# Attention of a fused hybrid layer: where the denominators are spread, which engine inverts them, and how the output bias is added

## Chip, cores, metric

One core of one Trainium2 chip runs the whole program. The metric is device time in microseconds (us). Engines are called PE (TensorE; PEld its weight loads), DVE (VectorE), ACT (ScalarE), POOL (GpSimd) and SP (SyncE, which issues most DMAs).

## Reference

Eight sequences of 512 tokens, width 128, pass through four stages: a selective state-space block, a mixture of experts, a sparse attention, and the same mixture of experts again. Each stage adds to the residual. Only the attention is touched:

```python
qkv = _layernorm(x) @ w_qkv + b_qkv            # 16 heads of 8 channels
scores = einsum('bhid,bhjd->bhij', q, k) * 8 ** -0.5
scores = where((j % 32 == 0) | (abs(i - j) <= 64), scores, -inf)
out = einsum('bhij,bhjd->bhid', softmax(scores), v)
x = x + out.transpose(0, 2, 1, 3).reshape(b, n, 128) @ w_out + b_out
```

## The kernel before

Every engine has its own instruction stream, written by hand and tied to the others by semaphores. In the attention stage the unit of work is a batch b (512 tokens, 16 heads in four groups of four), and all engines step through b = 0 to 7. `att_step(b)` on PE is: `att_heads(b)`, `att_scores(b+1)`, `att_max(b+1)`, `att_spread(b, 1)`, `att_project(b+2)`, `att_out(b)`. Steps 2 and 3 are a hardware loop. Steps 0, 1 and 5 carry extra DVE work for the neighbouring stages, and step 6 has no projection; the heads of batch 7 follow step 6 and run into the next stage.

- **Heads** (`att_heads`). For each group of heads PE makes the far scores (every 32nd key, bank1, L1566 and L1570) and ACT exponentiates them (L1104). For each head PE makes the near scores (L1582, L1589) in one of two PSUM tiles `score` and ACT exponentiates them into `pt` (L1106). Then PE multiplies with the values into bank6 or bank7 (L1604, L1613). Each head's values carry a column of ones, so that the ninth row of a head's 16 rows is its denominator. After groups 1 and 3 ACT copies the sums into `ots[q]` (L1093), q = 0 and 1.
- **Spread** (`att_spread(b, q)`, L1645). A matmul with the constant `den_pick` copies each head's denominator over its 16 rows, into bank0. DVE inverts it into `otn[q]` (L2191) and multiplies with `ots[q]` (L2193): `att_normalise`. For q=0 this lies inside the heads; for q=1 it lies behind `att_max`, and waits until ACT has read the maxima out of bank0 (L1080).
- **Scores and maxima** of the next batch (the maxima pass). 64 small matmuls put the far scores into bank0 and bank1 (L1519), reduced by DVE (L2171). Then come 16 units, four query tiles of four groups each: PE makes a unit (L1537, L1543) in one of the two `score` tiles, and DVE reduces it (L2177). PE may start a unit only when DVE has reduced the one two before. DVE ends with the negated maxima `mxn` (L2187).
- **Stacking the maxima**. `att_max` transposes `mxn` into bank0 (L1552), ACT and POOL split it into three bf16 parts (L1080, L1083, L812, L1085, L815), and SP writes these with six small DMAs as extra rows of the queries `qs` (L599). `att_heads` of that batch waits for all six (`a_ml`, L1620) before its first matmul.
- **Projection** of batch b+2 (L1492, L1498, L1502), read by DVE (L2156 to L2145).
- **Output** (`att_out`). For each of four token tiles: a matmul of one row (`ones_row` by `bo_row`, L1650) lays down the bias, and two matmuls with `wo_sb` add the products (L1653). It waits for `otn` of q=1 (`a_on`). DVE adds the result to X (L2198).

On DVE a step is: optional work, `att_normalise(b, 0)`, optional work, `att_maxima(b+1)`, `att_normalise(b, 1)`, `att_inputs(b+2)`, `att_residual(b)`. The optional work that lies between `att_normalise(b, 0)` and the maxima is, in step 0, five rounds of adding expert outputs to X (`moe_finish`, L2013); in steps 1 and 5, a reciprocal and 16 normalisations (L1780, L1790).

Of the kernel before, what the change touches and what calls it, by code (L numbers as in the profile page):

```python
# [5 lines left out]
def hybrid_layer_kernel(nc, x, w_in, b_in, w_gate, b_gate, conv_w, conv_b, a_log, d_skip, w_delta,  # L6
# [28 lines left out]
    B, L, D = x.shape  # L35
# [60 lines left out]
    with ctx:  # L96
# [143 lines left out]
        bo_row = tmp("bo_row", [1, D])  # L240
# [140 lines left out]
        a_rd = sem("a_rd")  # L381
        a_on = sem("a_on")
# [7 lines left out]
        def _(sp):  # L390
# [153 lines left out]
            def attention_loads():  # L544

                bv = b_qkv[2 * D:]
                loads = [(wqkv_sb[:, :], w_qkv), (bo_row[:, :], att_b_out.rearrange("(a n) -> a n", a=1)),
# [14 lines left out]
                for e in range(2):  # L562
                    for r in range(R):
                        at = 32 * r + VA * e
                        sp.dma_start(wo_sb[at:at + DH, :, :], wo[e, r]).then_inc(a_wo, 16)

# [71 lines left out]
        def _(pool):  # L638
# [158 lines left out]
            if "att" in stages:  # L797
# [23 lines left out]
                pool.wait_ge(a_w, 16 * 10)  # L821
# [20 lines left out]
        def _(act):  # L842
# [232 lines left out]
            def att_split_max(b, p, k):  # L1075
# [4 lines left out]
                nc.scalar.activation(m_f, bank[0][0:NH, :], ACT.Copy).then_inc(a_ma, 1)  # L1080
# [6 lines left out]
            def att_exps(b, p, at_head=None, slots=pt):  # L1087
# [7 lines left out]
                for h_ in range(NH):  # L1095
# [13 lines left out]
                    if h_ == 2 * R + 1:  # L1109
                        sums(0)  # L1110
                sums(1)

            for k, stage in enumerate(stages):
# [31 lines left out]
                else:  # L1145
# [5 lines left out]
                    def att_step(b, p, i, more=True, at_head=None, turn=None):  # L1151

                        att_exps(b, p, at_head)
                        if turn:
                            turn()
                        if more:
                            att_xt(b + 2, p)
                        att_split_max(b + 1, 1 - p, i)
# [18 lines left out]
        def _(pe):  # L1177
# [279 lines left out]
            def att_project_first(part):  # L1457
# [3 lines left out]
                if part == 0:  # L1461
                    pe.wait_ge(a_w, 16 * 10)
# [43 lines left out]
            def att_scores(b, p, k, between=None):  # L1506
# [17 lines left out]
                for qt in range(TB):  # L1524
                    if between and qt == 1:
                        between()
                    lo, hi = reach[qt]
# [20 lines left out]
            def att_max(b, p):  # L1548

                pe.wait_ge(a_mn, b + 1)  # L1550
                for qt in range(TB):
                    mm = nc.tensor.transpose(bank[0][0:NH, ts(qt, P)], mxn[:, qt, :, :].rearrange("p z m -> p (z m)"), ident[:, :])  # L1552
# [80 lines left out]
            def att_spread(b, q, last, n_bank=0):  # L1633
# [7 lines left out]
                elif not last:  # L1641
                    pe.wait_ge(a_ma, 3 * (b + 1) + 1)
# [4 lines left out]
            def att_out(b, n_bank=0):  # L1647
                pe.wait_ge(a_on, PAIRS * (b + 1))
                for t in range(TB):
                    nc.tensor.matmul(bank[n_bank][:, ts(t, P)], ones_row[:, :], bo_row[:, :], start=True, stop=False,  # L1650
                                     skip_group_check=True)
                    for q in range(PAIRS):
                        mm = nc.tensor.matmul(bank[n_bank][:, ts(t, P)], otn[:, q, ts(t, P)], wo_sb[:, q, :], start=False,  # L1653
# [3 lines left out]
            def att_step(b, p, k, project=True, between=None, counts=None):  # L1657
# [4 lines left out]
                att_spread(b, 1, False)  # L1662
# [7 lines left out]
            for k, stage in enumerate(stages):  # L1670
# [48 lines left out]
                else:  # L1719
                    pe.wait_ge(a_wo, 16 * 2 * R)  # L1720
# [4 lines left out]
                    pe.wait_ge(a_w, 16 * 10)  # L1725
# [29 lines left out]
        def _(dve):  # L1755
# [433 lines left out]
            def att_normalise(b, g, n_bank=0):  # L2189
                dve.wait_ge(a_dn, PAIRS * b + g + 1)  # L2190
                vec.reciprocal(otn[:, g, :], bank[n_bank][:, :]).then_inc(a_rd, 1)  # L2191
                dve.wait_ge(a_rd, PAIRS * b + g + 1)
# [158 lines left out]
```

## Time and profile before

| | us |
|---|---|
| three runs | 1725.77, 1732.41, 1729.81 (median 1729.81) |
| the profiled execution, its time | 1729.76 |
| its span | 1727.9 |
| PE busy | 1477.8 (86%) |
| DVE busy | 1018.6 (59%) |
| ACT busy | 729.0 (42%) |
| mean granted clock of PE | 0.928 |

The attention stage proper lies from about 887 to 1427 us of the span. Times in the trace are counted from the start of the span. A timeline row gives the start, the length, the engine, the line and the tiles; merged instructions carry a count, and a bracket tells how long the engine was idle before it and what ended that. The granted clock is 1.0 at 2.4 GHz and 0.5 at 1.2 GHz. Busy time of an engine that nobody waits for costs nothing.

### The profile page before, as it was taken

Reading aid. Unit: us, or ns where it says so; the run is one execution under the profiler, and the core shown is the slowest. Engines: PE = TensorE matmul, PEld = TensorE weight load, DVE = VectorE, ACT = ScalarE, POOL = GpSimd, SP = SyncE. Lnnn points to the kernel's source line nnn. Section 1 sums busy time; section 2 is a strip of 40 time slices with the busy share of each in tenths; the row PEclk is TensorE's granted clock in tenths of the full one; section 3 lists DMA queues with packets and bytes.
Section 4 is the critical chain, followed back from the end, with each engine's and each line's share of the span. In section 5 each row is a group of like instructions: output and inputs, shape, how many; then the busy total and the mean of one; then the engine's idle time right before and its main releaser. Section 6 shows DMA issues by size and latency. Waiting matters only on the chain. (4 is left out here: it accounts for less than half of the span.)

```text
span 1727.9 us, 24548 instructions
## 1 busy us (share of the span) xinstructions
PE 1477.8 (86%) x7732; PEld 765.1 (44%) x7757; DVE 1018.6 (59%) x1711; ACT 729.0 (42%) x1158; POOL 701.5 (41%) x492
## 2 busy tenths in 40 slices
PE   5888988988756599969987899899898798998995
PEld 2333433433332366646643334334343245665664
DVE  6999999999978333225452854643646614432443
ACT  4556655664622244324524244234233244443442
POOL 4678778768637306460025101101102420161752
PEclk8999999999978699989997999999998879999998
DMA  6223122212710212131323032032022020122233
GB/s 175 100 77 117 74 74 74 74 53 89 123 49 24 85 34 84 46 95 42 70 55 89 2 56 53 6 56 57 20 37 59 29 72 22 42 85 39 69 82 96
DMA packets 110133, 111.76 MB, mean 65 GB/s; under 512 B 28130, under 2 KB 100964, under 8 KB 105428
## 3 DMA queue, kind: packets, MB, share of 16 engines
q1 hardware_dynamic: 101620, 93.12, 20.5%
q0 software_dynamic: 8416, 17.38, 3.3%
q8 instruction: 56, 0.92, 0.2%
q14 instruction: 41, 0.34, 0.1%
HBM read 77.48 MB, written 32.59 MB: 64 GB/s over the span
## 5 line engine op out<-in xcount | busy, mean ns | idle before, releaser
L699 POOL TENSOR_TENSOR dbu<-u,wd_sb 128x1024 f32<-128x1024 f32 x128 | 300.4, 2352 | 113.3 <-DVE h L1883 110.1
L2057 DVE TENSOR_TENSOR hid<-sg,score 128x512 f32<-128x512 f32 x156 | 107.1, 687 | 285.6 <-PE score L1395 276.5
L1337 PE MATMUL score<-hc,ident 128*128 128x512 f32 x512 | 256.5, 625 | 5.3 <-DVE gated L1860 5.3
L1883 DVE TENSOR_TENSOR_SCAN h<-bank,dbu 128x512 f32<-128x512 f32 x176 | 209.1, 1210 | 24.1 <-ACT bank L1004 12.1
L1004 ACT ACTIVATE bank<-dt,a_neg 128x512 f32<-128x512 f32 x176 | 120.4, 687 | 171.0 <-DVE h L1883 161.4
L1412 PEld LDWEIGHTS bank<-wd_sb,hidT 128*128 128x128 f32 x1248 | 152.9, 193 | 48.5 <-issue 48.1
L1412 PE MATMUL bank<-wd_sb,hidT 128*128 x1248 | 166.8, 277 | 3.9 <-ACT hidT L1035 3.3
L1035 ACT ACTIVATE hidT<-score 128x512 f32<-128x512 f32 x156 | 93.0, 596 | 181.4 <-PE score L1403 180.0
L1395 PE MATMUL bank<-wg_sb,xgT 128*128 x312 | 167.6, 620 | 2.0 <-ACT xgT L1021 2.0
L2191 DVE RECIPROCAL otn<-bank 128x512 f32<-128x512 f32 x16 | 53.7, 3358 | 188.6 <-PE bank L1645 188.6
L1395 PE MATMUL score<-wu_sb,xgT 128*128 x312 | 163.0, 604 | 0.0
L1853 DVE TENSOR_TENSOR hc<-h,score 128x1024 f32<-128x1024 f32 x128 | 153.0, 1195 | 0.5 <-PE score L1328 0.5
L722 POOL DMA_INDIRECT sorted_x<-xna_late,row x64 | 62.0, 969 | 200.3 <-DVE expert L2001 181.4
L2177 DVE TENSOR_REDUCE mxw<-score 128x4 f32<-128x768 f32 (+1 forms) x128 | 131.6, 1084 | 14.7 <-PE score L1543 12.0
L1337 PEld LDWEIGHTS score<-hc,ident 128*128 128x128 f32 x512 | 101.7, 200 | 86.9 <-issue 81.4
L812 POOL TENSOR_TENSOR qk_r<-qk_r,m_p 16x512 f32<-16x512 f32 x8 | 9.1, 1143 | 319.7 <-ACT m_p L1083 319.7
L1328 PE MATMUL score<-bc,pick 96*128 96x512 bf16 x128 | 51.2, 400 | 84.3 <-DVE hc L1853 83.4
L774 POOL DMA_INDIRECT xnT<-sorted_y,row x80 | 76.0, 950 | 95.4 <-DMA sorted_y<-y_sb 71.8
L1028 ACT ACTIVATE sg<-bank 128x512 f32<-128x512 f32 x156 | 93.1, 597 | 49.0 <-PE bank L1395 48.9
L1403 PE MATMUL score<-ident,hid 128*128 128x128 f32 x624 | 98.7, 282 | 15.2 <-DVE hid L2057 14.7
L1883 DVE TENSOR_TENSOR_SCAN h<-score,dbu 128x512 f32<-128x512 f32 x80 | 96.8, 1210 | 5.3 <-POOL dbu L699 1.4
L1537 PE MATMUL score<-consts_b,identb 128*128 128x512 bf16 x256 | 79.0, 391 | 23.0 <-DVE mxw L2177 22.8
(256 smaller groups left out, 2233.3 us busy)
## 6 DMA issues: line engine op xcount, KB each, us to landing
wd_sb<-b_rows SPq DMA_DIRECT2D x32, 1024.0 KB, 4.7
xg<-sorted_x SPq DMA_DIRECT2D x156, 64.0 KB
sorted_y<-y_sb SPq DMA_DIRECT2D x117, 64.0 KB, 1.6
qk_parts<-qk_p SPq DMA_DIRECT2D x8, 768.0 KB, 3.8
qs<-qk_parts SPq DMA_DIRECT2D x96, 64.0 KB
ks<-qk_parts SPq DMA_DIRECT2D x96, 64.0 KB
wd_sb<-in_L_ffn_Wdown_dram SPq DMA_DIRECT2D x2, 2048.0 KB, 9.9
sorted_x<-zeros SPq DMA_DIRECT2D x1, 2574.0 KB, 28.0
```

Source lines behind the costliest of these rows:

```text
L699: nc.gpsimd.tensor_tensor(dbu[:, n % 2, :, :], u[:, p, :, :], b_sb[:, n % (2 * QUAD), None, :].to_broadcast([P, J, L]), ALU.mult).then_inc ...
L1004: nc.scalar.activation(decay[i % DECAYS][:, :], dt[:, p, j, :], ACT.Exp, scale=a_neg[:, j, n:n + 1]).then_inc(s_da, 1)
L1028: nc.scalar.activation(sg[:, p, :], bank[p][:, :], ACT.Silu).then_inc(s_sg, 1)
L1035: nc.scalar.activation(hidT[:, p, :, :], bank[4][:, :].rearrange("p (c n) -> p c n", c=HC), ACT.Copy).then_inc(s_ht, 1)
L1337: mm = nc.tensor.matmul(bank_y[j][:, :], ident[:, :], hc[:, q, j, :], start=(n == 0), stop=(n == NS - 1))
L1395: nc.tensor.matmul(out[:, None, :], xgT[:, p, :], w[:, ds(e, 1), :], start=True, stop=True).then_inc(done, 1)
L1403: mm = nc.tensor.transpose(bank[4][:, ts(ch, P)], hid[:, p, ts(ch, P)], ident[:, :])
L1412: mm = nc.tensor.matmul(bank[6][:, None, 0:P], hidT[:, p, ch, :], wd_sb[:, ds(e, 1), ch, :], start=(ch == 0), stop=(ch == HC - 1))
L1853: vec.tensor_tensor(hc[:, q, :, :], h[:, q, :, :], bank_c[:, None, :].to_broadcast([P, J, L]), ALU.mult).then_inc(s_hc, 1)
L1883: vec.tensor_tensor_scan(h[:, n % 2, j, :], decay[(J * n + j) % DECAYS][:, :], dbu[:, n % 2, j, :], 0.0, ALU.mult, ALU.add).then_inc(s_h, 1)
L2057: vec.tensor_tensor(hid[:, p, :], sg[:, p, :], bank[2 + p][:, :], ALU.mult).then_inc(s_hd, 1)
L2177: vec.tensor_reduce(mxw[:, qt, :, 2 * g:2 * g + 2], score[(G * qt + g) % 2][:, :, lo:hi].rearrange("p (z m) k -> p z m k", z=2), AX.X, ALU ...
```

## The change

The spread of q=1 is taken out of the tail of the step and put on PE ahead of the ninth of the 16 units of the next batch's maxima pass. It no longer waits for ACT's read of the maxima, which now go through bank1, but for DVE's reduction of bank0. The 14 reciprocals of batches 0 to 6 become two ACT instructions each, a logarithm from PSUM and an exponential of its negative. The first pair of a step stands behind the last exponential of the heads and ahead of the copy `ots[1]`; the second stands behind `att_xt`, ahead of `att_split_max`. DVE keeps the multiplication, at its old place in its order. Batch 7 keeps DVE's reciprocals. The bias is loaded as row 8 of `wo_sb` for q=0, where `otn` holds a denominator times its own inverse, and the 32 bias matmuls go.

```diff
@@ att_reciprocal, att_exps on ACT @@
-            def att_exps(b, p, at_head=None, slots=pt):
+            def att_reciprocal(b, q):
+                act.wait_ge(a_dn, PAIRS * b + q + 1)
+                nc.scalar.activation(otn[:, q, :], bank[0][:, :], ACT.Ln).then_inc(a_rd, 1)
+                act.wait_ge(a_rd, PAIRS * b + q + 1)
+                nc.scalar.activation(otn[:, q, :], otn[:, q, :], ACT.Exp, scale=-1.0).then_inc(a_rx, 1)
+
+            def att_exps(b, p, at_head=None, slots=pt, more_heads=False):
...
                     if h_ == 2 * R + 1:
                         sums(0)
+                if more_heads:
+                    att_reciprocal(b, 0)
                 sums(1)
...
-                        att_exps(b, p, at_head)
+                        att_exps(b, p, at_head, more_heads=True)
                         if turn:
                             turn()
                         if more:
                             att_xt(b + 2, p)
+                        att_reciprocal(b, 1)
                         att_split_max(b + 1, 1 - p, i)
@@ att_split_max on ACT, att_max on PE: bank[0] becomes bank[1] @@
-                nc.scalar.activation(m_f, bank[0][0:NH, :], ACT.Copy).then_inc(a_ma, 1)
+                nc.scalar.activation(m_f, bank[1][0:NH, :], ACT.Copy).then_inc(a_ma, 1)
@@ att_scores, att_spread, att_out, att_step on PE @@
                     if between and qt == 1:
                         between()
+                    if qt == 2 and not (isinstance(b, int) and b == 0):
+                        att_spread(b - 1, 1, False)
...
                 elif not last:
-                    pe.wait_ge(a_ma, 3 * (b + 1) + 1)
+                    pe.wait_ge(a_ms, 2 * (b + 2))
...
-                    nc.tensor.matmul(bank[n_bank][:, ts(t, P)], ones_row[:, :], bo_row[:, :], start=True, stop=False,
-                                     skip_group_check=True)
                     for q in range(PAIRS):
-                        mm = nc.tensor.matmul(bank[n_bank][:, ts(t, P)], otn[:, q, ts(t, P)], wo_sb[:, q, :], start=False,
+                        mm = nc.tensor.matmul(bank[n_bank][:, ts(t, P)], otn[:, q, ts(t, P)], wo_sb[:, q, :], start=(q == 0),
                                               stop=(q == PAIRS - 1), skip_group_check=True)
...
-                att_spread(b, 1, False)
@@ att_normalise on DVE @@
-                dve.wait_ge(a_dn, PAIRS * b + g + 1)
-                vec.reciprocal(otn[:, g, :], bank[n_bank][:, :]).then_inc(a_rd, 1)
-                dve.wait_ge(a_rd, PAIRS * b + g + 1)
+                if isinstance(b, int) and b == B - 1:
+                    dve.wait_ge(a_dn, PAIRS * b + g + 1)
+                    vec.reciprocal(otn[:, g, :], bank[n_bank][:, :]).then_inc(a_rd, 1)
+                    dve.wait_ge(a_rd, PAIRS * b + g + 1)
+                else:
+                    dve.wait_ge(a_rx, PAIRS * b + g + 1)
                 vec.tensor_tensor(otn[:, g, :], ots[:, g, :], otn[:, g, :], ALU.mult).then_inc(a_on, 1)
@@ SP @@
+                sp.dma_start(wo_sb[DH:DH + 1, 0, :], att_b_out.rearrange("(a n) -> a n", a=1)).then_inc(a_wo, 16)
```

The rest of the diff removes `bo_row` and its load, adds the semaphore `a_rx`, and adjusts three counts of loads.

PE's order at the end of step 1, from the last unit of the maxima pass to the output of batch 1. Before:

```order
L1543 MATMUL score<-ks,qs 128x192 x4
L1552 MATMUL bank<-ident,mxn 16x128 x4
L1645 MATMUL bank<-ots,zeros 128x512
L1492 MATMUL bank<-xt,wqkv_sb 128x512 x2
L1498 MATMUL score<-wqkv_sb,xt 128x128 x4
L1502 MATMUL score<-wqkv_sb,xt 16x32 x4
L1650 MATMUL bank<-bo_row,ones_row 128x128
L1653 MATMUL bank<-wo_sb,otn 128x128 x2
```

and now, first the end of the second query tile of the maxima pass with the spread behind it, then the tail:

```order
L1550 MATMUL score<-consts_b,identb 128x512 x2
L1556 MATMUL score<-ks,qs 128x256 x4
L1658 MATMUL bank<-ots,zeros 128x512
L1550 MATMUL score<-consts_b,identb 128x512 x2
L1556 MATMUL score<-ks,qs 128x256 x4
```

```order
L1565 MATMUL bank<-ident,mxn 16x128 x4
L1503 MATMUL bank<-xt,wqkv_sb 128x512 x2
L1509 MATMUL score<-wqkv_sb,xt 128x128 x4
L1513 MATMUL score<-wqkv_sb,xt 16x32 x4
L1664 MATMUL bank<-wo_sb,otn 128x128 x8
L1744 UNCONDITIONAL_BRANCH
L1579 MATMUL bank<-consts_b,identb 128x512
L1583 MATMUL bank<-qs,ks 16x512 x4
```

The spread (L1645, now L1658) moved from behind the transposes (L1552, now L1565) to ahead of the ninth unit (L1550, L1556) of the pass, and the output's eight matmuls (L1664) stand together, ahead of the first matmuls of the heads (L1579, L1583).

ACT's order in step 0, from the exponentials of the last group of heads to the read of the transposed maxima. Before:

```order
L1104 ACTIVATE pts<-bank 128x512
L1106 ACTIVATE wd_sb<-score 128x896 x4
L1093 ACTIVATE ots<-bank 128x512
L1073 ACTIVATE xt<-xnT 128x512
L1080 ACTIVATE qk_r<-bank 16x512
```

and now:

```order
L1112 ACTIVATE pts<-bank 128x512
L1114 ACTIVATE wd_sb<-score 128x896 x4
L1091 ACTIVATE otn<-bank 128x512
L1093 ACTIVATE otn<-otn 128x512
L1101 ACTIVATE ots<-bank 128x512
L1075 ACTIVATE xt<-xnT 128x512
L1091 ACTIVATE otn<-bank 128x512
L1093 ACTIVATE otn<-otn 128x512
L1082 ACTIVATE qk_r<-bank 16x512
```

Lines 1091 and 1093 are the new logarithm and exponential. The first pair stands behind the last exponential of the heads.

DVE keeps its order: in step 0 the multiplication (L2193, now L2206) still has five rounds of expert additions and then the maxima behind it.

## Rows read from the trace of the kernel before

**Rows 1.** Page, parts 1 and 5: busy us (share) of each engine; the reciprocals' group.
```profile
PE 1477.8 (86%) x7732; PEld 765.1 (44%) x7757; DVE 1018.6 (59%) x1711; ACT 729.0 (42%) x1158; POOL 701.5 (41%) x492
...
L2191 DVE RECIPROCAL otn<-bank 128x512 f32<-128x512 f32 x16 | 53.7, 3358 | 188.6 <-PE bank L1645 188.6
```

**Rows 2.** Timeline, step b=2, tail: start us, us, engine, instruction, [idle <- releaser].
```profile
1087.32 0.60 ACT L1093 ACTIVATE ots<-bank 128x512 f32<-128x512 f32 x1 [1.84 <-PE bank L1613]
1106.85 0.20 DVE L2187 TENSOR_SCALAR mxn<-mxs 128x64 f32<-128x64 f32 x1
1107.74 0.59 ACT L1080 ACTIVATE qk_r<-bank 16x512 f32<-16x512 f32 x1 [19.30 <-PE bank L1552]
1108.47 1.76 PE L1645 MATMUL bank<-ots,zeros 128*128 128x512 f32 x2 [0.77 <-ACT qk_r L1080]
1112.12 4.06 SPq L599 DMA_DIRECT2D qs<-m_p  x6
1114.41 0.48 PE L1650 MATMUL bank<-bo_row,ones_row 1*128 1x128 f32 x2 [0.31 <-DVE otn L2193]
1114.82 0.71 PE L1653 MATMUL bank<-wo_sb,otn 128*128 128x128 f32 x4
1118.42 0.10 PEld L1566 LDWEIGHTS bank<-consts_b,identb 128*128 128x128 bf16 x1
```

**Rows 3.** Timeline, before the heads of batch 0: the stacking DMAs, the waiting matmul.
```profile
914.56 4.19 SPq L599 DMA_DIRECT2D qs<-m_p  x6
920.64 0.62 PE L1570 MATMUL bank<-qs,ks 51*16 51x512 bf16 x4 [8.17 <-DMA qs<-m_p]
```

**Rows 4.** Stretches: length, PE, PEld, DVE, ACT, POOL busy, granted clock, DMA share, GB/s.
```profile
914.56:919.75 5.19, 0.00 (x0) 0.00 (x0) 5.12 (x7) 1.06 (x1) 3.90 (x2) 0.80 0.04 10
1112.12:1117.50 5.38, 5.07 (x36) 3.68 (x34) 5.12 (x14) 1.06 (x1) 0.66 (x1) 0.99 0.05 11
```

**Rows 5.** Timeline, maxima pass of step b=2: one unit on PE, twelve reductions on DVE.
```profile
1098.22 0.60 PE L1537 MATMUL score<-consts_b,identb 128*128 128x512 bf16 x2 [0.20 <-DVE mxw L2177]
1098.76 0.39 PE L1543 MATMUL score<-ks,qs 48*128 48x256 bf16 x4
1093.55 13.01 DVE L2177 TENSOR_REDUCE mxw<-score 128x4 f32<-128x1024 f32 x12 [0.17 <-PE score L1543]
```

**Rows 6.** Timeline, step b=0, then b=1: last exponentials, and what DVE does meanwhile.
```profile
955.29 1.94 ACT L1106 ACTIVATE wd_sb<-score 128x896 f32<-128x896 f32 x2 [2.81 <-PE score L1589]
952.96 0.61 DVE L2013 SCALAR_TENSOR_TENSOR X<-xnT,pick_w,X 128x128 f32<-128x128 f32 x2
960.18 1.29 DVE L2171 TENSOR_REDUCE mxs<-bank 128x32 f32<-128x512 f32 x2 [1.26 <-PE bank L1519]
...
1018.38 1.94 ACT L1106 ACTIVATE wd_sb<-score 128x896 f32<-128x896 f32 x2 [2.81 <-PE score L1589]
1016.04 0.25 DVE L1780 RECIPROCAL rstd<-std 128x16 f32<-128x16 f32 x1
1023.26 1.29 DVE L2171 TENSOR_REDUCE mxs<-bank 128x32 f32<-128x512 f32 x2 [2.75 <-PE bank L1519]
```

**Rows 7.** Stretches, columns as in 4: idle PE ahead of heads 0, 6 and 7.
```profile
912.50:917.50 5.00, 0.00 (x0) 0.00 (x0) 4.89 (x15) 2.24 (x3) 3.42 (x3) 1.00 0.03 7
1309.25:1310.60 1.35, 0.00 (x0) 0.00 (x0) 1.31 (x3) 0.00 (x0) 0.00 (x0) 1.00 0.03 6
1375.80:1380.00 4.20, 0.02 (x2) 0.01 (x1) 4.05 (x2) 0.37 (x1) 3.10 (x3) 0.50 0.06 20
```

**Rows 8.** Stretches: first matmul to first spread of heads 0, 2, 6 and 7.
```profile
920.09:947.79 27.70, 26.90 (x153) 9.51 (x155) 1.63 (x6) 12.36 (x15) 15.24 (x17) 0.67 0.53 125
1118.42:1138.38 19.96, 19.47 (x156) 7.92 (x156) 0.69 (x1) 13.09 (x16) 2.67 (x2) 1.00 0.45 89
1315.44:1340.91 25.47, 24.86 (x160) 9.47 (x161) 12.41 (x39) 13.29 (x17) 8.45 (x8) 0.77 0.51 109
1387.14:1415.19 28.05, 27.44 (x156) 9.55 (x157) 0.69 (x1) 12.37 (x15) 8.06 (x9) 0.67 0.14 51
```

More of the change, by code:

```diff
@@ L239, in hybrid_layer_kernel @@
         wo_sb = tmp("wo_sb", [P, PAIRS, D])
-        bo_row = tmp("bo_row", [1, D])
         bqk_sb = tmp("bqk_sb", [P, 2])
@@ L381, in hybrid_layer_kernel @@
         a_rd = sem("a_rd")
+        a_rx = sem("a_rx")
         a_on = sem("a_on")
@@ L546, in attention_loads @@
                 bv = b_qkv[2 * D:]
-                loads = [(wqkv_sb[:, :], w_qkv), (bo_row[:, :], att_b_out.rearrange("(a n) -> a n", a=1)),
+                loads = [(wqkv_sb[:, :], w_qkv),
                          (bqk_sb[:, :], b_qkv[0:2 * D].rearrange("(c p) -> p c", p=P)),
@@ L819, in att_next @@
                     att_split_max(b, p)
-                pool.wait_ge(a_w, 16 * 10)
+                pool.wait_ge(a_w, 16 * 9)
                 nc.gpsimd.tensor_copy(consts_b[:, :], consts_f).then_inc(a_cst, 1)
@@ L1461, in att_project_first @@
                 if part == 0:
-                    pe.wait_ge(a_w, 16 * 10)
+                    pe.wait_ge(a_w, 16 * 9)
                     pe.wait_ge(a_cst, 7 + 2 * R)
@@ L1551, in att_max @@
                 for qt in range(TB):
-                    mm = nc.tensor.transpose(bank[0][0:NH, ts(qt, P)], mxn[:, qt, :, :].rearrange("p z m -> p (z m)"), ident[:, :])
+                    mm = nc.tensor.transpose(bank[1][0:NH, ts(qt, P)], mxn[:, qt, :, :].rearrange("p z m -> p (z m)"), ident[:, :])
                 mm.then_inc(a_mt, 1)
@@ L1719, in _ @@
                 else:
-                    pe.wait_ge(a_wo, 16 * 2 * R)
+                    pe.wait_ge(a_wo, 16 * (2 * R + 1))
                     pe.wait_ge(s_cst, 9)
@@ L1724, in _ @@
                     att_project(1, 1)
-                    pe.wait_ge(a_w, 16 * 10)
+                    pe.wait_ge(a_w, 16 * 9)
                     att_step(0, 0, 0)
```

## Prediction

> **What bounds the kernel now.** The page comes first: PE is busy 86% of the span, DVE 59%, and the 16 reciprocals that the change is about hold DVE for 53.7 us, 3.36 us each [rows 1]. That says nothing yet of what they cost, since DVE has idle time, so the next view is the timeline of one step of the attention stage, and in it the waits. An undisturbed step (b=2) has three parts: heads, where PE works nearly without a break until ACT's copy at 1087.32; the maxima pass of the next batch to 1107.05, paced by DVE's reductions; and a tail of 11.4 us until the next heads start at 1118.42 [rows 2].
>
> In the pass the reader is to see who waits: PE starts a unit 0.20 us after it could have, released by DVE, and twelve reductions run back to back in 13.0 us (1.08 us each, 1.14 us for the wide ones) [rows 5]. DVE is the bound there, PE next, by a fifth of a microsecond per unit.
>
> In the tail two chains run side by side. One is PE's own: transposes, a wait for ACT's read, the spread, projection, output, next heads. The other goes from ACT's read of the maxima at 1107.74 through POOL to six DMAs, whose issue begins at 1112.12 [rows 2], and the heads wait for all six. In batch 0, where PE had nothing left to do, this chain was the one waited for: issue at 914.56, last bytes by 919.75, PE released at 920.09, so 5.53 us from first issue to release [rows 3, 4]. In step b=2 the bytes flow from 1112.12 to about 1117.50 [rows 4]. Adding 5.53 us to 1112.12 gives 1117.65, only 0.8 us before PE starts the heads anyway. This is the number that decides how much a shorter tail can give.
>
> **The change, part by part.** The profiled execution took 1729.76 us (1.86 us more than its span), which is the median of the three runs (1729.81) for all purposes, so sums against it need no correction.
>
> *Shorter tail.* Out of PE's tail go the wait for ACT's read and the spread (ACT's read begins at 1107.74, the spread at 1108.47, and it takes PE about 1 us at full clock), and the bias matmuls, 0.42 us for each of four token tiles, from 1114.41 to 1114.82 [rows 2], 1.7 us in all. Also the reciprocal stops holding the output back. PE's chain thus ends 3 us or more sooner. But the heads can't start before the DMAs land, and nothing in that chain gets shorter. I take first issue plus 5.53 us as the new start in every step. Read in all steps as for b=2 here, from issue and start, this gives 1.4, 1.1, 0.8, 1.1, 1.1 and 1.0 us for steps 0 to 5. Step 6 has no projection, PE stood idle for 4.2 us up to 1380.0 for the reciprocal [rows 7], and its heads started at 1387.14 [rows 8]; it gives 4.2 us. Sum: **-10.7 us**. The bounds are 0 (the DMAs land later than in batch 0) and -25 (they never bind).
>
> *Spread inside the pass.* Seven spreads, ahead of the ninth unit. PE needs some 0.95 us for one and has the slack of 0.20 us, plus the 0.15 us by which a unit is ready before DVE takes it: a unit lasts 1.14 us, and PE's part, 0.54 us from 1098.22 to 1098.76 and then 0.39 us, 0.93 us [rows 5]. The remainder, 0.6 us, stalls DVE once in each pass: **+4.2 us**. Bounds: 0, if DVE's lag covers it, and 7.7 at 1.1 us each.
>
> *The first pair on ACT.* It runs behind the last exponential of the heads, where ACT was idle for 1.84 us ahead of its copy at 1087.32 [rows 2]. One pass of ACT over 512 columns takes 0.59 to 0.60 us [rows 2], so the pair takes 1.25 us with its own wait, fits, and DVE's multiplication of 0.69 us ends before the far scores are there. In steps 2, 3, 4 and 6 it costs nothing; the cover is PE's last value matmuls. The inverse of q=0, however, now exists only at the end of the heads, where DVE had it in their middle. In step 0 DVE's remaining expert additions stand behind the multiplication: 5.95 us from 952.96, after which DVE was idle for 1.26 us until the far scores were there, and began at 960.18 [rows 6]. Now the last exponential ends at 957.23 (955.29 plus 1.94), the pair at 958.5, the multiplication at 959.2, the additions at 965.1: the maxima begin 5.0 us later. In step 1 the last exponential ends at 1020.32, the multiplication at 1022.25, and 4.47 us of normalisation (16 of them and a small reciprocal, from 1016.04) end at 1026.7 instead of before 1023.26 [rows 6]: 3.5 us. Step 5 carries the same work at the same places: 3.5 us. DVE is the bound in the pass, so all of it counts: **+12.0 us**. PE has only two tiles to fill and stands idle for 4 to 5 us meanwhile; for clock lost to that I add **+2 us** (bounds 0 and 5, two to four units at half clock in each of the three).
>
> *The second pair on ACT* lies in the pass, where ACT waited some 20 us for the transposes. Cover: the rest of the pass. The change's order on ACT has as many table loads as before, 24, so logarithm and exponential share one. If the spread came too late the multiplication and the output would wait; it has eight units, 8 us, to spare.
>
> *Clock of the heads.* This is the largest term. PE's new idle time lies directly ahead of the heads: the output ends some 2 to 4 us before the DMAs land. The trace has three such places. Ahead of heads 0 PE was idle for over 5 us, ahead of the output of step 5 for 1.35 us, ahead of that of step 6 for 4.2 us [rows 7]. In all three the granted clock stood at 0.5, the 1.2 GHz level, when the heads began, and stayed there well into them: from first matmul to first spread they took 27.70, 25.47 and 28.05 us at a mean clock of 0.67, 0.77 and 0.67, against 19.96 us at 1.00 for heads 2 [rows 8]. So such heads cost 5.5 to 8.1 us. In the other steps the clock also fell at the end of the pass, but PE's unbroken tail brought it back before the heads. With the gap moved behind the output I expect a low start in four of the five batches 1 to 5, at 6 us each, where the gap is shorter than the longest above: **+24 us**. Batches 6 and 7 pay already. Bounds: 0 and 40.
>
> The Trainium skill, "TensorE: Matmul & The Clock Gate", in the section on why this matters for kernels, asks for no idle gaps of PE between bursts of matmuls, since the clock is then taken down and only sustained work gives it back; this speaks against a change that leaves PE idle there, and the trace agrees, with 27.70 us against 19.96 us [rows 8].
>
> *Last output.* That of batch 7 stands in the next stage, where PE is the bound: four bias parts of 0.42 us, **-1.7 us**. The load of the bias in another place costs nothing; it is one small DMA among nine, tens of microseconds ahead.
>
> Sum: -10.7 + 4.2 + 12.0 + 2 + 24 - 1.7 = +29.8, so **1759 us** (1729.76 + 29.8 = 1759.6, rounded down), 1.7% slower.
>
> **Rivals.**
> *The clock holds.* The gap is too short to bring the clock down. Then the sum is without 24 and 2: +3.8, 1733.5 us, no change. For it: in step b=2 the clock survived the shorter idle time within the pass. Against it: 1.35 us were enough in step 5, though sparse matmuls followed. Chance 0.15.
> *The tail was the bound all along.* If the six DMAs land earlier than in batch 0 (the queues are quieter), the heads start as soon as PE is ready, 3.5 us earlier in six steps and 8 in the seventh, 29 us, with no gap and no clock loss: -29 + 4.2 + 12.0 - 1.7 = -14.5, 1715 us, faster. It decides from a landing of less than about 4 us after first issue. Against it: bytes still flow at 1117.5, 5.4 us after the first issue [rows 4], and issuing alone takes 4.06 us [rows 2]. Chance 0.05.
> *Every heads phase falls and stays low longer.* Five times 8.1 us and spreads at their upper bound: +29.8 + 16.5 + 3.5 = +49.8, near 1780 us. Chance 0.08.
> The forecast as such keeps 0.72.
>
> **How the numbers follow.** The range leaves out the faster rival and most of the two slowest: from 1733 us, where the clock holds, to 1774 us, the forecast with 7 us per low start in all five batches and the spreads at 1 us. About 0.5%, 8.6 us, is what a measurement of this kernel can tell from no change, so faster is below 1721 and slower above 1738.5. Faster: 0.06. Same: the first rival and the lower edge of the forecast, 0.17. Slower: the rest of the forecast and the slowest case, 0.77.
>
> **What would show it.** In the profile after: PE idle for 2 us or more ahead of each heads phase, released by the stacking DMAs; granted clock of 0.5 at the start of most heads, and 25 to 28 us from their first matmul to the first spread; the first reduction of steps 0, 1 and 5 later by 5.0, 3.5 and 3.5 us, counted from the last exponential of the heads; one wait of DVE of 0.6 us in the middle of each pass; no more table loads. Heads of batches 1 to 5 at 20 us, or a tail that PE fills up to the first far matmul, would prove me wrong.

## The result and the profile after

The changed kernel takes 1771.03 us (median of 4 runs, 1765.58 to 1777.18), the kernel before 1731.11 us (4 runs, 1725.77 to 1750.85): ratio 1.024, 95% interval 1.020 to 1.027, **slower**. The profiled execution took 1765.58 us (span 1763.8 us, mean granted clock 0.910, before 1727.9 us and 0.928). It is 35.8 us above the profiled one of before.

First what the change did as it says. From the page of the changed kernel, section 5 (busy, mean ns of one, idle time ahead and what ended it), the multiplications and the reductions of the maxima pass:

```profile
L2206 DVE TENSOR_TENSOR otn<-ots,otn 128x512 f32<-128x512 f32 x16 | 11.0, 689 | 255.2 <-ACT otn L1093 255.1
L2187 DVE TENSOR_REDUCE mxw<-score 128x4 f32<-128x768 f32 (+1 forms) x128 | 132.5, 1084 | 24.1 <-PE score L1556 21.8
```

DVE now gets the 14 inverses of batches 0 to 6 from ACT's exponential (L1093). Now the end of one step, which answers to [rows 2]: the timeline of the changed kernel from the maxima's end of batch 3 (start us, duration, engine, line, operation, idle time ahead and its releaser).

```profile
1125.39 0.19 DVE L2197 TENSOR_SCALAR mxn<-mxs 128x64 f32<-128x64 f32 x1
1126.46 3.07 PE L1503 MATMUL bank<-xt,wqkv_sb 128*128 128x512 f32 x4
1126.70 0.59 ACT L1082 ACTIVATE qk_r<-bank 16x512 f32<-16x512 f32 x1 [9.59 <-PE bank L1565]
1130.57 2.05 PE L1664 MATMUL bank<-wo_sb,otn 128*128 128x128 f32 x16
1131.09 4.06 SPq L601 DMA_DIRECT2D qs<-m_p  x6
1136.49 0.10 PEld L1579 LDWEIGHTS bank<-consts_b,identb 128*128 128x128 bf16 x1 [4.06 <-DMA qs<-m_p]
1137.03 0.62 PE L1583 MATMUL bank<-qs,ks 51*16 51x512 bf16 x4 [4.41 <-DMA qs<-m_p]
```

No wait and no spread stands between the transposes and the projection any more, and PE's output is over at 1132.6. Then PE stands idle until the six stacking DMAs have landed, 5.40 us after their first issue. The same wait ends 5.37 to 5.41 us after first issue ahead of all of heads 1 to 7, and lasts 3.88 to 5.21 us in front of heads 1 to 6, 7.95 us in front of heads 7.

What the clock does is in the windows of the same kernel (start:end, length, PE busy and instructions, granted clock, DMA share, GB/s; the windows below have the same columns): first the idle time ahead of heads 3 and what follows, then heads 1 to 7 from the first matmul, then the beginning of two passes.

```profile
1129.00:1132.70 3.70, 3.62 (x34) 1.00 0.01 2
1132.70:1136.50 3.80, 0.00 (x0) 0.89 0.06 13
1136.50:1141.00 4.50, 3.97 (x16) 0.50 0.54 175
...
989.85:1016.60 26.75, 25.95 (x153) 0.70 0.55 87
1066.10:1093.92 27.82, 27.02 (x153) 0.67 0.41 85
1136.49:1163.31 26.82, 26.02 (x153) 0.70 0.48 89
1205.48:1233.58 28.10, 27.31 (x154) 0.66 0.56 85
1276.10:1303.09 26.99, 26.19 (x153) 0.69 0.54 87
1359.41:1384.75 25.34, 24.55 (x157) 0.77 0.59 106
1426.88:1453.58 26.70, 25.90 (x154) 0.70 0.30 109
...
961.00:965.00 4.00, 4.00 (x18) 0.50 0.00 0
1036.00:1040.00 4.00, 4.00 (x18) 0.50 0.00 0
```

At the output the clock is at full speed, it falls while PE is idle, and heads 3 begin at 0.50, the 1.2 GHz level. All five heads phases of batches 1 to 5 look like that now; in [rows 8] the phase that starts at 1118.42, which is batch 3 (the prediction says heads 2), took 19.96 us at 1.00. The windows begin at the first weight load of the phase, half a microsecond ahead of the first far matmul from which the table below counts.

The start of the pass behind heads 0, which answers to the first part of [rows 6]:

```profile
950.29 0.59 ACT L1091 ACTIVATE otn<-bank 128x512 f32<-128x512 f32 x1
950.91 0.63 ACT L1093 ACTIVATE otn<-otn 128x512 f32<-128x512 f32 x1
951.57 0.69 DVE L2206 TENSOR_TENSOR otn<-ots,otn 128x512 f32<-128x512 f32 x1 [37.01 <-ACT otn L1093]
952.18 0.61 DVE L2023 SCALAR_TENSOR_TENSOR X<-xnT,pick_w,X 128x128 f32<-128x128 f32 x2
957.52 0.61 DVE L2023 SCALAR_TENSOR_TENSOR X<-xna_early,pick_w,X 128x128 f32<-128x128 f32 x2
958.17 1.29 DVE L2181 TENSOR_REDUCE mxs<-bank 128x32 f32<-128x512 f32 x2
```

DVE stands still for 37 us, multiplies, and only then does ten pairs of additions (the first and the last are shown); the far scores had long been there when its reduction began at 958.17.

And the spread within the pass of batch 3, timeline again:

```profile
1114.69 1.13 PE L1658 MATMUL bank<-ots,zeros 128*128 128x512 f32 x2
1116.62 3.49 DVE L2187 TENSOR_REDUCE mxw<-score 128x4 f32<-128x1024 f32 x3 [0.58 <-PE score L1556]
```

One wait of 0.58 us on DVE, in each pass. The whole stage can be cut into four pieces per step (tail, heads, first spread to first reduction, reductions) and both traces laid side by side. The first spread is that of q=0. The table gives the sums, worked out from the starts of the rows named; "tail" is from the maxima's negation (L2187 before, L2197 after) to the first far matmul of the heads (L1570, L1583).

| piece | before | after | difference |
|---|---|---|---|
| 8 tails | 104.9 | 93.3 | -11.6 |
| heads 1 to 5, first far matmul to first spread | 97.5 | 133.8 | +36.3 |
| heads 0, 6 and 7 | 79.1 | 77.7 | -1.4 |
| first spread to first reduction, 7 times | 86.7 | 98.0 | +11.3 |
| first reduction to negation, 7 passes | 139.9 | 150.2 | +10.3 |
| sum | 508.1 | 552.9 | +44.8 |

The pass is 0.66 us longer in the four undisturbed steps (19.09 against 18.43 us); 7 times that are 4.6 us, and the other 5.7 us lie in the passes behind heads 0, 1 and 5, which PE ran in part at the low clock, as the last two windows above show for two of them. The rest of the 35.8 us lies outside: the stage starts 6.4 us earlier in this execution (its first negation is at 907.09 us before and at 900.65 after; the mean clock between 600 and 800 us was 0.97 after and 0.93 before, in code that the change leaves alone), and what follows the last heads is 2.6 us shorter.

### The profile page after: what moved, and what is told of

It is laid out like the page before. It is cut to its first block and busy times, and to the rows that moved or that the text cites. A ratio compares the mean times of both kernels' runs of the same rounds, so it can differ in the third digit from the quotient of the medians.

```text
span 1763.8 us, 24434 instructions
## 1 busy us (share of the span) xinstructions
PE 1480.6 (84%) x7668; PEld 755.3 (43%) x7693; DVE 973.9 (55%) x1697; ACT 747.5 (42%) x1186; POOL 701.8 (40%) x492
## 3 DMA queue, kind: packets, MB, share of 16 engines
q1 hardware_dynamic: 101620, 93.12, 20.1%
## 5 line engine op out<-in xcount | busy, mean ns | idle before, releaser
L2206 DVE TENSOR_TENSOR otn<-ots,otn 128x512 f32<-128x512 f32 x16 | 11.0, 689 | 255.2 <-ACT otn L1093 255.1
L2187 DVE TENSOR_REDUCE mxw<-score 128x4 f32<-128x768 f32 (+1 forms) x128 | 132.5, 1084 | 24.1 <-PE score L1556 21.8
L1414 PE MATMUL score<-ident,hid 128*128 128x128 f32 x624 | 97.8, 280 | 14.9 <-DVE hid L2067 14.3
L1550 PE MATMUL score<-consts_b,identb 128*128 128x512 bf16 x256 | 81.8, 403 | 32.9 <-DVE mxw L2187 32.9
```

The lines of the kernel that those rows point to most:

```text
L1414: mm = nc.tensor.transpose(bank[4][:, ts(ch, P)], hid[:, p, ts(ch, P)], ident[:, :])
L2187: vec.tensor_reduce(mxw[:, qt, :, 2 * g:2 * g + 2], score[(G * qt + g) % 2][:, :, lo:hi].rearrange("p (z m) k -> p z m k", z=2), AX.X, ALU ...
```

## Experiments

Ratios are to the kernel before on the same chip, over several runs of each. Tails, heads, passes and the whole stage are measured as in the table above, in each kernel's one profiled execution. Such an execution can lie several microseconds off the median of its kernel (bias_only 1713.66 against 1721.02 us, first_pair_act 1737.25 against 1744.13, pass_only 1741.73 against 1749.43), so the pieces explain a ratio only within that.

**1. Matmuls in the idle time: fill_gap and fill_whole.** On the changed kernel:

```diff
+            def att_fill(b, n):
+                pe.wait_ge(a_ma, 3 * (b + 1) + 1)
+                for _ in range(n):
+                    nc.tensor.matmul(bank[1][:, :], identb[:, :], far_k, start=True, stop=True, skip_group_check=True)
...
                 att_out(b)
+                att_fill(b, 16 if project else 34)
```

> The changed kernel with matmuls that only keep PE at work put behind each output of the attention stage: they write a bank that the heads overwrite first thing, 16 of 512 columns (34 in the step without a projection), about 3.4 us (7.2 us) at full clock, while PE otherwise stands idle for 3.9 us (8 us) there. Theory (idle time of PE ahead of the heads lets the clock fall): heads of batches 1 to 5 take 20 us again instead of 26.2 to 27.6, heads 6 and 7 20 us instead of 24.8 and 26.2, the start of the heads stays where it is: 40 to 47 us less than the changed kernel, ratio to before 0.995 to 1.002. Rival (the heads are slower by themselves, since ACT works on the logarithm pair or banks were exchanged): nothing changes, ratio 1.023.

Ratio 1.011 (1.006 to 1.015). That misses the expected 0.995 to 1.002: of seven phases only three (heads 1, 4 and 7) came back to full clock. Windows of fill_gap over heads 1 and 2, and how PE was released ahead of each:

```profile
994.02:1013.45 19.43, 19.18 (x155) 1.00 0.56 104
1063.35:1088.75 25.40, 25.15 (x154) 0.73 0.45 94
```

```profile
993.70 0.10 PEld L1579 LDWEIGHTS bank<-consts_b,identb 128*128 128x128 bf16 x1 [2.03 <-DMA qs<-m_p]
1063.03 0.10 PEld L1579 LDWEIGHTS bank<-consts_b,identb 128*128 128x128 bf16 x1 [2.03 <-DMA qs<-m_p]
```

The filling was too short: behind the same wait of 2.03 us the clock held once and fell once. So the second dose, 24 and 38 in place of 16 and 34:

> As fill_gap, with 24 of the matmuls instead of 16 (38 instead of 34 in the step without a projection): 5.1 us at full clock instead of 3.4 us. In fill_gap PE still stood idle for some 1.4 us between the last of them and the heads, and of the seven heads phases behind such a gap three ran at full clock (19.4 us) and four fell to the low one (25.4 to 27.6 us). Theory (idle time directly ahead of the heads is what lets the clock fall): with no idle time left all seven take 19.4 to 20 us, 24 us less than fill_gap; the heads start up to 0.3 us later. Ratio to before 0.995 to 1.000. Rival (the fall has a cause other than the idle time, for instance the traffic of the stacking DMAs): still three or four phases in seven at 25 us or more, ratio 1.010.

Ratio 0.998 (0.996 to 1.000). Windows of fill_whole over heads 3 and 6, and its filling ahead of heads 3:

```profile
1131.27:1150.69 19.42, 19.42 (x155) 1.00 0.57 105
1332.48:1352.44 19.96, 19.96 (x159) 1.00 0.59 106
```

```profile
1125.78 5.34 PE L1671 MATMUL bank<-consts_b,identb 128*128 128x512 bf16 x24
```

All of heads 1 to 7 now run at a granted clock of 1.00, 19.4 us each (heads 6: 20.0), though nothing of the logarithms, the banks or the DMAs is different. The slower heads were the clock, and what let the clock fall was the idle time. The filling wasn't quite free: heads 1, 3 and 7 start 12.7, 12.7 and 12.9 us behind the negation instead of 11.6, 11.6 and 11.2, since PE ran part of those tails at the low clock and the filling ended behind the DMAs' landing; up to 0.3 us had been expected. Without the clock loss ahead of its heads the change takes as long as the kernel before; heads 6 and 7, slow in both kernels, are 4.7 and 7.9 us shorter than before here and pay for DVE's late work.

**2. The reverse, on the kernel before: late_maxima.** Idle time of 3.4 to 3.9 us ahead of heads 2 to 5 is made there by four more subtractions of POOL ahead of the last term of the maxima. They write rows that nobody reads, for which the tile `m_p` becomes the first rows of a larger tile `m_all`; nothing else is different.

```diff
-        m_p = tmp("m_p", [NH, 3, L], bf16)
+        m_all = tmp("m_all", [P, 3, L], bf16)
+        m_p = m_all[0:NH, :, :]
...
+                    for n in range(0 if isinstance(b, int) and b < 2 else 4):
+                        idle = m_all[32 * (n // 3 + 1):32 * (n // 3 + 1) + NH, n % 3, :]
+                        nc.gpsimd.tensor_tensor(idle, m_r, m_p[:, 1, :], ALU.subtract)
                     nc.gpsimd.tensor_tensor(m_p[:, 2, :], m_r, m_p[:, 1, :], ALU.subtract).then_inc(a_mp, 1)
```

> The kernel before with four more subtractions of POOL (1.14 us each, into rows that nobody reads) ahead of its last one in the maxima's chain, for batches 2 to 7: the stacking DMAs are issued 4.6 us later, PE's tail is as long as before, and PE stands idle for 3.5 to 3.9 us directly ahead of heads 2 to 6. Nothing else of the change is there: ACT does no logarithms, banks, spread and bias are as before. Theory: heads 2 to 5 take 25 to 28 us instead of 19.5: 4 times 6.8 us beside the delay itself of 3.5 to 3.9 us in 6 steps (22 us): +49 us, ratio 1.028. Rival (idle time there does nothing to the clock; something else of the change does): the delay alone, +22 us, ratio 1.013, heads 2 to 5 at 19.5 us.

Ratio 1.033 (1.030 to 1.037). Release of PE ahead of heads 3 of late_maxima, and the windows over heads 1 (not delayed) and 3:

```profile
1132.84 0.10 PEld L1570 LDWEIGHTS bank<-consts_b,identb 128*128 128x128 bf16 x1 [3.85 <-DMA qs<-m_all]
```

```profile
988.06:1007.60 19.54, 19.45 (x156) 1.00 0.44 84
1133.38:1160.58 27.20, 27.20 (x155) 0.68 0.47 87
```

Heads 2 to 5 take 27.2 to 27.5 us behind the idle time, heads 1 without it 19.5. That makes +31 us for four phases; the tails are 17 us longer. The rival's 1.013 is ruled out. The ratio is above the expected 1.028; in the trace the stage is 53.8 us longer where 49 were expected, of which 3.7 us lie in the passes.

**3. DVE's order: late_product.** The changed kernel with the multiplication behind the other work:

```diff
-                att_normalise(b, 0)
                 if between:
                     between[1]()
                     between[2]()
+                att_normalise(b, 0)
```

> The changed kernel with DVE's multiplication of the first pair moved behind the work that DVE does in steps 0, 1 and 5 (expert additions, normalisation). Theory (that work is late by the wait for ACT's inverse): from the first spread to the first reduction of the pass 12.4 us in every step again instead of 17.2, 15.6 and 15.6: 11.3 us less, and of the 1.5 to 2.2 us by which those three passes are longer than the others most comes back too, together 13 to 17 us: ratio to before 1.014 to 1.016. Rival (the wait is DVE's own work, whatever its order): ratio 1.023.

Ratio 1.018 (1.015 to 1.021), a median 15.1 us below that of the changed kernel. Timeline of late_product, same place as above:

```profile
953.55 0.69 DVE L2206 TENSOR_TENSOR otn<-ots,otn 128x512 f32<-128x512 f32 x1 [7.22 <-ACT otn L1093]
955.31 1.29 DVE L2181 TENSOR_REDUCE mxs<-bank 128x32 f32<-128x512 f32 x2 [1.07 <-PE bank L1530]
```

The reduction waits for PE again, not for DVE's additions. From first spread to first reduction it is 12.4 us in all seven steps: -11.3 us, as expected, and the passes give back 4.1 us of the 5.7. The ratio is a little above the expected 1.016; the heads are as slow as in the changed kernel (135.6 us for heads 1 to 5).

**4. Parts of the change alone, on the kernel before.** bias_only takes only the `wo_sb` and `bo_row` lines of the diff:

> The kernel before with only the output bias as a row of the weights: PE's tail is 1.7 us shorter, the stacking DMAs are not. If they land 5.4 us after their first issue, the heads start 0.8 to 1.3 us earlier, with PE idle for 0.4 to 0.9 us ahead of them. Theory with a gap too short for the clock to fall: 6 steps of 1 us and 1.7 us in the last output, 7 to 9 us less, ratio 0.995. If even such a gap brings the clock down: heads of batches 1 to 5 at 26 to 28 us, 28 us more, ratio 1.015. If the DMAs don't bind: 8 times 1.7 us less, ratio 0.992.

Ratio 0.995 (0.992 to 0.999). That is the number of the first case, but not its mechanism: in the trace the tails are 14.2 us shorter, heads 1 to 5 are 13.7 us longer, and heads 6 and 7, slow in the kernel before, are 11.0 us shorter, so that the match is luck. Windows over heads 3 and 4, and PE's release ahead of them:

```profile
1108.84:1128.72 19.88, 19.18 (x153) 1.00 0.45 98
1170.52:1196.03 25.51, 25.20 (x153) 0.73 0.44 93
```

```profile
1108.51 0.10 PEld L1567 LDWEIGHTS bank<-consts_b,identb 128*128 128x128 bf16 x1 [1.90 <-DMA qs<-m_p]
1170.19 0.10 PEld L1567 LDWEIGHTS bank<-consts_b,identb 128*128 128x128 bf16 x1 [1.63 <-DMA qs<-m_p]
```

Taking 1.7 us out of the tail is enough to make PE wait for the DMAs. Two phases of five fell (heads 4 and 5, the latter 5.5 us after its first matmul), and not those behind the longest waits.

pass_only moves only the second spread (and the maxima to bank 1):

> The kernel before with only the second spread moved inside the maxima pass (and the maxima turned in bank 1 instead of bank 0); reciprocals on DVE and the bias matmuls as before. Theory: each of 7 passes 0.66 us longer (+4.6 us), as in the changed kernel, so the spread itself and not ACT's work does that. PE's tail is some 1.7 us shorter, the heads start when the stacking DMAs land, 1 us sooner each (-6 us), and in the step without a projection 3 to 4 us sooner. With full clock in the heads -5 to -6 us, ratio 0.997; the short idle time ahead of the heads may bring some of heads 1 to 5 down, up to 1.010. Rival (ACT's logarithm pair stretches the pass): passes as before, 18.42 us.

Ratio 1.012 (1.007 to 1.017), at the expectation's upper end of 1.010 within its interval. Six of the seven passes are 0.66 us longer, as in the changed kernel, so that is the spread and not ACT's work. The pass of step 5 is 2.3 us longer. It varies by itself: in bias_only, which leaves the pass alone, it is 1.3 us longer than before. The heads went all the way: all of heads 1 to 5 take 25.5 to 26.4 us, behind waits of 1.7 to 2.4 us. Three of them begin at the low clock, and in heads 3 and 5 it falls within 2 us of the first matmul.

first_pair_act has only the logarithm pair for q=0:

```diff
+                if more_heads:
+                    att_reciprocal(b, 0)
                 sums(1)
```

> The kernel before with only the first pair's reciprocal on ACT behind the heads; the second pair's reciprocal, the spread and the bias as before. Theory: the product for q=0 waits for ACT, so the DVE work of steps 0, 1 and 5 ends late: +11.3 us, and +5.7 us in those three passes from the clock; PE's tail is as before, so the heads stay at 20 us: +17 us, ratio 1.010. Rival (ACT's pair is what slows the heads): heads of batches 1 to 5 at 26 to 28 us, ratio above 1.025.

Ratio 1.013 (1.009 to 1.016). Heads 1 to 5 stay at 19.4 to 19.5 us at a clock of 1.00 with ACT's pair in place, here heads 3:

```profile
1127.16:1146.70 19.54, 19.19 (x154) 1.00 0.46 86
```

First spread to first reduction is longer by 11.9 us in all. The passes are longer by 3.7 us, nearly all of it in steps 0 and 1, where DVE is late; the undisturbed ones are as before. The first pair on ACT slows neither the heads nor the undisturbed passes, it only makes DVE late.

The three ratios multiply to 1.020 (0.995 x 1.012 x 1.013), against the whole at 1.024. That isn't a proof that the parts add up: a phase of heads can lose its clock only once, and pass_only alone already loses it in all five.

**5. The DMAs by term: terms_apart and before_terms.** The first two of three terms of the maxima are there well ahead of the last:

```diff
-                    sp.wait_ge(a_mp, 2 * b + 2)
-                    for z in range(2):
-                        for t in range(3):
+                    for t in range(3):
+                        sp.wait_ge(a_mp if t == 2 else a_ma, 2 * b + 2 if t == 2 else 3 * b + 2 + t)
+                        for z in range(2):
```

On the changed kernel:

> The changed kernel with the six stacking DMAs issued in three pairs, each as soon as its own term of the maxima is written, instead of all behind the last term: the last pair lands some 1.4 us behind its issue, so the heads start about 8.4 us behind the maxima's end instead of 11.1. Theory (the DMA chain is what the heads wait for): 7 tails shorter by 2.6 us, 18 us less; the idle time of PE ahead of the heads shrinks from 3.9 to 1.3 us, by fill_gap a length at which some of the heads phases keep full clock and some don't: between 0 and 4 of 5 kept, 0 to 27 us less. Ratio to before 0.998 to 1.013. Rival (the landing is set by something else than the issue): ratio 1.023.

Ratio 1.008 (1.005 to 1.011). The 8 tails sum to 69.4 us instead of 93.3: 4.8 us less in batch 0 (some 2 us of it not the edit's, see before_terms) and 2.7 us in each of the others, where 2.6 was expected. The heads kept full clock in one phase of five only, behind a wait of 1.1 us; the other four came behind 2.6 to 3.3 us.

On the kernel before:

> The kernel before with only the stacking DMAs issued in three pairs, each behind its own term. Theory (in the kernel before PE's own tail is the bound in batches 1 to 7 and the DMAs are in batch 0): heads 0 start 2.6 us sooner, all others at the same distance behind the maxima's end, within 0.5 us; -3 us, ratio 0.998. Rival (the DMAs are the bound already in the kernel before): 2 to 2.6 us sooner in each batch, 16 to 20 us less, ratio 0.990.

Ratio 1.001 (0.997 to 1.005). Heads 0 start 4.8 us sooner (the tail is 8.8 instead of 13.6 us), more than the 2.6 us expected. But the first tail is 11.5 to 11.8 us also in five variants without this edit (bias_only, pass_only, late_maxima, late_product, fill_gap), against 13.6 in the profile of before, so some 2 us of the 4.8 aren't the edit's. The tails of the others are 0.5 us shorter on average, 1.4 us at most. So the forecast's reading, that the kernel before was bound there by PE's own tail and not by the DMAs, holds. Heads 1 fell to the low clock in the profiled execution and took 27.4 us. PE hadn't waited for the DMAs ahead of them, but for 1.3 us for DVE's multiplication ahead of the output, as long as in step 5 of the kernel before [rows 7]. Heads 6 and 7 were 10.6 us shorter in return.

**6. Parts put together.** before_terms_bias is the kernel before with the DMAs by term and the bias as a row:

> The kernel before with the DMAs by term and the bias as a row of the weights; spread and reciprocals as before. Theory: with the DMAs out of the way PE's tail is the bound and every microsecond taken out of it counts: 1.7 us in each of 7 tails (12 us), 2.6 us in batch 0, 1.7 us in the last output: 16 us less, and no idle time ahead of the heads, so heads 1 to 5 at 19.5 us: ratio 0.990. If shortening the tail lets the clock fall all the same, as in bias_only in two of five: +12 us, ratio 0.997.

Ratio 0.990 (0.985 to 0.995): the expected number, by another sum. The tails are 16.3 us shorter, but heads 1 to 5 are 14.9 us longer in all, two of them at a mean clock of 0.80, and heads 7 at 20.1 instead of 27.3 us make up for half of that. PE's waits in heads 3 of before_terms_bias (who waited for whom, us in total, times, longest) name the next bound:

```profile
PE bank L1571 <- DVE vs_ L2144: 1.3, 1, 1.3
PE score L1583 <- ACT pt L1107: 1.2, 1, 1.2
```

With the DMAs out of the way the heads wait for DVE's values, which stand behind its second reciprocal.

all_three is the changed kernel with edits 1, 3 and 5 and 12 filling matmuls (24 in the step without a projection):

> The changed kernel with three edits together: DMAs by term (as terms_apart), the multiplication behind DVE's other work (as late_product), and 12 filling matmuls (24 in the step without a projection) ahead of the heads, 2.6 us at full clock. Theory: to the profile of before, tails shorter by 4.3 us each in 7 steps (30 us) and by 3 us more in the last, passes longer by 0.66 us (4.6 us), heads 1 to 7 at 19.5 us (-13 us, from batches 6 and 7), the last output -1.7 us: together 40 to 45 us less than before, ratio 0.975. If the clock falls in half of the phases all the same: 17 us less, ratio 0.99.

Ratio 0.978 (0.974 to 0.981), 1684.48 us against 1726.27 us: faster than both kernels. Timeline of all_three ahead of heads 3, and the windows over heads 3 and 4:

```profile
1096.81 4.91 SPq L601 DMA_DIRECT2D qs<-m_p  x6
1099.96 2.05 PE L1664 MATMUL bank<-wo_sb,otn 128*128 128x128 f32 x16
1101.85 2.75 PE L1671 MATMUL bank<-consts_b,identb 128*128 128x512 bf16 x12
1104.74 0.41 PE L1583 MATMUL bank<-qs,ks 51*16 51x512 bf16 x4
```

```profile
1104.74:1124.17 19.43, 19.43 (x156) 1.00 0.49 90
1164.57:1183.99 19.42, 19.42 (x155) 1.00 0.51 98
```

All of heads 1 to 7 are at full clock, and the stage from the first negation to the last first spread takes 468.1 us against 508.1 before.

all_but_act leaves ACT's logarithms out of it again: all reciprocals on DVE (so the first multiplication stands at its old place), and 9 filling matmuls in every step.

> As all_three, with all reciprocals on DVE as in the kernel before (spread inside the pass, bias as a row, DMAs by term, 9 filling matmuls ahead of the heads). Theory: the first pair's reciprocal lies in DVE's idle time in the heads, the second pair's, 3.4 us and the product 0.7 us, ends 4.3 us behind the maxima's end and PE's output 6.4 us behind it, still 2 us ahead of the landing of the DMAs at 8.4 us: the logarithm pair is worth nothing, ratio 0.975 to 0.980 as all_three. Rival (the reciprocals on ACT are what lets the tail shrink): tails 2 us longer or more, 14 us, ratio 0.985 or more.

Ratio 0.978 (0.973 to 0.982), stage 468.9 us. Heads 3 and 4 of all_but_act:

```profile
1100.01:1119.44 19.43, 19.18 (x155) 1.00 0.47 88
1159.29:1179.12 19.83, 19.18 (x154) 1.00 0.42 93
```

The reciprocals on ACT, the largest part of the diff, are worth nothing measurable once the rest is in order; the intervals of both ratios are some 0.4% wide to each side.

## Why the prediction came out as it did

1759 us was forecast with a range of 1733 to 1774, and 1771 measured: inside, but 3 us from the upper end. The mechanisms were the forecast ones; the sizes of the clock terms were not. Against the two profiled executions, term by term:

- **Shorter tail, -10.7 us:** measured -11.6 us. First issue plus 5.53 us was the right rule; the landing took 5.37 to 5.41 us. The rival "the tail was the bound all along" needed a landing less than about 4 us after the first issue. It fails by this landing and by PE's wait for it ahead of all heads. before_terms doesn't speak against it: it shows only what forecast and rival both assumed, that PE's own tail was the bound in the kernel before.
- **Spread inside the pass, +4.2 us:** +4.6 us (7 times 0.66), with a wait of 0.58 us for the 0.6 that was worked out; pass_only gives the same passes without ACT in six steps of seven.
- **First pair on ACT, +12.0 us in steps 0, 1 and 5:** 4.84 + 3.24 + 3.24 = +11.3 us, and late_product takes exactly that away.
- **Clock in those three passes, +2 us:** +5.7 us, above the upper bound of 5. The cause was named rightly, the size was not: the estimate put it low between its ends, and no row of before had both such idle time and such sparse work after it. late_product gives back 4.1 us of it. Of the other 1.6 us 1.4 lie in step 1 and stay open. The pass of step 5 is a poor measure: in pass_only, where DVE isn't late, it is longer by 1.6 us more than the spread accounts for.
- **Second pair on ACT, 0:** its cover, the rest of the pass, held. In step 2 the exponential ends at 1117.12 us, and DVE's multiplication starts at 1125.50 behind the maxima, without waiting.
- **Clock of the heads, +24 us:** this is the step that was mis-sized: +36.3 us. All five phases of batches 1 to 5 fell, not four, and each cost 6.7 to 8.0 us (7.3 on average), not 6. The idle time ahead of them, 3.9 to 5.2 us, resembled that ahead of heads 0 and heads 7 of before, which were 8 us longer than full speed [rows 7, 8]; the shorter one ahead of heads 6, with 5.5 us, should have had less weight. Batches 6 and 7 did already pay, as said: +0.1 and -1.1 us.
- **Last output, -1.7 us:** it lies within the -2.6 us behind the last heads and wasn't measured apart.

By its measured sizes the sum would be -11.6 + 4.6 + 11.3 + 5.7 + 36.3 - 1.7 = +44.6 us, which is 1774 us in the terms of the prediction, the very end of its range. The two clock terms alone were 16 us too small. The profiled run shows less than the sum only since it reached the stage 6.4 us earlier, which the change has no part in and which nobody forecast. The medians of the first comparison are 39.9 us apart. So the number is inside the range by a margin that is partly luck.

Of the rivals, "the clock holds" is what fill_whole builds for the heads. Its stage takes 509.4 us against 508.1; without the 12.6 us that it also saves in heads 6 and 7 it would be 13.9 us longer, where the rival, with the clock of the passes left out, had 3.8 + 1.7 us for the same stretch. So even this rival was too low, by the passes: 11.8 us longer there, 4.6 of it the spread. "Every heads phase falls and stays low longer" (1780 us) was half true: every one fell, but they stayed low for as long as in the trace of before, and the spreads cost 0.66 us and not 1.1. The phases at 7.3 us put the result between the forecast and this rival. The start at the low clock isn't a matter of the length of the wait alone: shorter waits let the clock fall as well (see the last section).

The Trainium skill, "TensorE: Matmul & The Clock Gate", in the section on why this matters for kernels, asks for no idle gaps of PE between bursts of matmuls. fill_whole follows it with work that serves nothing else, and the trace agrees: 19.4 us for heads 3 instead of 26.3, both from the first far matmul.

## What to carry to other kernels

Before shortening PE's work, find what PE waits for next: where that is a transfer, the time taken out of PE comes back as idle time, and in this kernel 4 to 5 us of it ahead of a dense phase cost 7 us more in that phase. Shorten the transfer's chain first (here by issuing each pair of DMAs as soon as its own data is there), and keep PE at work up to its end. When an operation moves to another engine, look at what stands behind its consumer on the old one: here a product of 0.69 us held back up to 6 us of work that it had nothing to do with.

## What the hardware showed that wasn't expected

- Whether the clock falls isn't told by the idle time ahead of the heads alone. In fill_gap six phases (heads 1 to 6) came behind a wait of 2.03 to 2.06 us: two ran at full clock, four did not. In bias_only the clock held behind 1.90 us and fell behind 1.63 us. Behind the waits of 3.4 to 5.2 us ahead of heads 1 to 5 of the changed kernel and 2 to 5 of late_maxima it fell each time; fill_whole and all_three, where PE waited for 0.8 us at most, had full clock in all seven. But in before_terms it fell ahead of heads 1 with no wait for the DMAs, during the output and behind a wait of 1.3 us. What decides in the cases between stays open.
- The clock can also fall well inside a phase: in before_terms_bias heads 2 began at 1.00 and were at 0.50 from 1058 to 1064 us. What brought that about wasn't tried.
- Matmuls that compute nothing of use cost little where PE would have waited: 24 of them, 5.34 us, in six steps and 38 in the seventh lengthened the tails by 2.3 us in all (95.6 against 93.3 us) and made the kernel 47 us faster than the changed one by the medians (1724.21 against 1771.03 us, in separate comparisons; the ratios to the kernel before are 0.998 and 1.024).
